# A mixture-of-experts convolution: router products as guests in the projection's PSUM bank, an unrolled program, the expert sum in halves, new orders

**Profile.** How to read it: one execution, slowest core, us unless ns; L and a number is a source line. 1 busy time by engine, 2 the same in 40 slices (tenths; PEclk the granted TensorE clock), 3 DMA queues, 4 the chain that set the end, 5 groups by cost and what they waited for, 6 DMA issues and landing times.

```text
span 1900.2 us, 30171 instructions
## 1 busy us (share of the span) xinstructions
PE 1808.1 (95%) x9636; PEld 747.5 (39%) x9636; DVE 1492.6 (79%) x1348; ACT 1569.8 (83%) x1634; POOL 1288.0 (68%) x948
## 2 busy tenths in 40 slices
PE   4799999999999999999999999999999999999998
PEld 1243433433434434334433344333343343444443
DVE  0787788788778877787887788778878878878886
ACT  4888888888888887888888888888888888888884
POOL 1667676777667677676766766767677667767774
PEclk9899999999999999999999999999999999999999
DMA  7365665655646655556646566465565565565454
GB/s 264 120 223 176 230 208 194 226 194 204 230 169 217 225 204 199 207 208 233 204 167 232 204 207 238 164 228 205 191 232 193 202 234 200 173 226 186 152 202 152
DMA packets 133935, 385.95 MB, mean 203 GB/s; under 512 B 14864, under 2 KB 14864, under 8 KB 125584
## 3 DMA queue, kind: packets, MB, share of 16 engines
q1 hardware_dynamic: 133776, 383.94, 58.1%
HBM read 182.55 MB, written 67.11 MB: 131 GB/s over the span
## 4 chain that ended last, share of the span: by engine, by line
PE 91%; DMA 2%; issue 2%; ACT 2%; DVE 2%; SPq 0%; ACTq 0%; DVEq 0%
PE mm L815 23%; PE mm L870 23%; PE mm L883 22%; PE mm L829 17%; PE mm L852 6%; DMA h2s<-sconv_out 1%; DVE out_d L754 1%; DMA x_sum<-x 1%; DVE acc L744 1%; ACT sconv_out L649 1%; DMA sel<-experts 0%; ACT x_sum L557 0%; ACT prod L609 0%; ACT h_rows L589 0%; ACT h L589 0%
## 5 line engine op out<-in xcount | busy, mean ns | idle before, releaser
L441 POOL TENSOR_TENSOR part_sum<-part_sum,prod 128x1008 f32<-128x1008 f32 (+3 forms) x512 | 1189.8, 2324 | 478.4 <-ACT prod L609 461.2
L744 DVE SCALAR_TENSOR_TENSOR acc<-h,sel,acc 128x1008 f32<-128x1008 f32 (+3 forms) x1024 | 1251.3, 1259 | 38.5 <-ACT acc L619 25.8
L609 ACT ACTIVATE prod<-h,sel 128x1008 f32<-128x1008 f32 (+3 forms) x512 | 561.9, 1122 | 4.4 <-POOL part_sum L441 4.4
L815 PE MATMUL mm<-x_d,sel 128*128 128x512 f32 x1024 | 466.8, 599 | 22.6 <-DVE out_d L754 18.3
L870 PE MATMUL mm<-h,proj_w 128*128 128x512 f32 x1024 | 450.0, 592 | 0.4 <-DVE x_d L767 0.4
L815 PEld LDWEIGHTS mm<-x_d,sel 128*128 128x128 f32 x1024 | 193.9, 191 | 266.9 <-issue 171.2
L870 PEld LDWEIGHTS mm<-h,proj_w 128*128 128x128 f32 x1024 | 193.4, 190 | 246.7 <-issue 218.8
L589 ACT ACTIVATE h<-mm,sel 128x1024 f32<-128x1024 f32 x192 | 230.6, 1201 | 68.6 <-PE mm L815 67.9
L883 PE MATMUL mm<-out_s,pw_s 128*128 128x512 f32 x512 | 247.1, 605 | 0.8 <-ACT sconv_out L649 0.8
L883 PE MATMUL mm<-out_d,pw_s 128*128 128x512 f32 x512 | 240.6, 592 | 0.0
L754 DVE SCALAR_TENSOR_TENSOR out_d<-x_d,gate_sum,mm 128x1024 f32<-128x1024 f32 x64 | 81.9, 1280 | 156.4 <-PE mm L870 156.4
(11 more groups left out here) (60 smaller groups left out, 750.2 us busy)
## 6 DMA issues: line engine op xcount, KB each, us to landing
x_slot<-xs SPq DMA_DIRECT2D x64, 1024.0 KB, 5.2
h_slot<-h_rows SPq DMA_DIRECT2D x256, 256.0 KB, 6.1
x_sum<-x SPq DMA_DIRECT2D x64, 512.0 KB, 5.8
x_d<-x SPq DMA_DIRECT2D x64, 512.0 KB, 6.0
h2s<-sconv_out SPq DMA_DIRECT2D x128, 256.0 KB, 4.3
h<-conv_out SPq DMA_DIRECT2D x128, 256.0 KB, 3.8
x_res<-x SPq DMA_DIRECT2D x64, 512.0 KB, 7.0
out<-x_res SPq DMA_DIRECT2D x64, 512.0 KB, 4.2
```

The lines of the kernel that those rows point to most:

```text
L441: nc.gpsimd.tensor_tensor(total, total, prod[:, (n - 1) % PRODS, rows, x0:x1], ALU.add).then_inc(pool_add, 1)
L609: nc.scalar.activation(dst[:, r0 - ROWS * c:r1 - ROWS * c, x0:x1], h[:, POOL_BLOCK, r0 + dy:r1 + dy, x0 + dx:x1 + dx], ACT.Copy, scale=wei ...
L744: nc.vector.scalar_tensor_tensor(dst, src, w, dst, ALU.mult, ALU.add).then_inc(dve_tap[b], 1)
L815: mmul = nc.tensor.matmul(ps[:, HALF * n:HALF * (n + 1)], weights(par, b // 2, X_EXP + P * (b % 2), P), x_d[:, par, ROWS * c + ROWS // 2 * ...
```

**Starting point.**

- median of 3 runs: 1901.19 us (1898.72 to 1902.95)
- profiled execution, its time / its span: 1901.98 us / 1900.2 us
- TensorE (PE) busy: 1808.1 us, 95%
- ScalarE (ACT) busy: 1569.8 us, 83%
- VectorE (DVE) busy: 1492.6 us, 79%
- GpSimd (POOL) busy: 1288.0 us, 68%
- weight loads of TensorE (PEld, overlap PE): 747.5 us, 39%
- expert sum, one eviction of 128 x 1024 by VectorE: 1280 ns, 64 of them
- mean share of the DMA queue of data: 58.1%
- chain that ended last, TensorE's share: 91%

**Task.**

```python
h = silu(dwconv3(x_s, sw_dw) * sbn1_s + sbn1_b)
out_s = silu(conv1x1(h, sw_pw) * sbn2_s + sbn2_b)
g = mean(x_d, axis=(2, 3))
g = silu(g @ rw1.T + rb1)
probs = softmax(g @ rw2.T + rb2)
topw, topi = top_k(probs, 2)          # gate: the two weights, zero elsewhere
def expert(we, s1, b1, wd, s2, b2, wp, s3, b3):
    h = silu(conv1x1(x_d, we) * s1 + b1)          # 128 -> 256 channels
    h = silu(dwconv3(h, wd) * s2 + b2)
    return conv1x1(h, wp) * s3 + b3 + x_d         # 256 -> 128
out_d = sum over e of gate[b, e] * expert_e(x_d)
out = conv1x1(concat([out_s, out_d]), pw) * bn_s + bn_b + x
```

**Patch.** The router product and the logits of all but the first two images lose their turns: they are written into half 0 of the buffer that a projection has just been given, the projection multiplies half 1 first, and begins half 0 when the guests have been read. The expert sum is read by halves, half 1 first. The hardware loops are gone, all 64 steps are laid out, and every wait is on a constant. All five orders are new, with other lags. CENTERS holds both blocks, so the branch of tap for t == 0 is not reached.

```diff
-PE_ORDER = (("spw", -2), ("expand", 1, 1), ("expand", 2, 1), ("proj", -2), ("router", 9), ("expand", 3, 2),
-            ("expand", 0, 1), ("sconv", -1), ("logit", 7), ("conv", -1), ("final", 0, -2), ("final", 1, -2))
+PE_ORDER = (("expand", 1, 1), ("expand", 2, 1), ("spw", -3), ("sconv", -2), ("final", 1, -3), ("expand", 3, 1),
+            ("final", 0, -3), ("expand", 0, 0), ("conv", -1), ("router", 7), ("logit", 6), ("proj", -2))
+ACT_ORDER = (("expert", 0, -2), ("expand", 0, 0), ("center", 0, -1), ("silu", 5), ("hidden", 7), ("conv", 0, -1),
+             ("prod", 6, -1), ("conv", 1, -1), ("prod", 7, -1), ("prod", 8, -1), ("prod", 0, 0), ("expert", 1, -1),
+             ("expand", 1, 2), ("expand", 2, 2), ("prod", 1, 0), ("shared_out", -2), ("center", 1, 0),
+             ("shared_hidden", 0, -1), ("prod", 2, 0), ("shared_hidden", 1, -1), ("prod", 3, 0), ("expert", 2, -1),
+             ("expand", 3, 2), ("prod", 4, 0), ("sum", 8), ("prod", 5, 0))
+DVE_ORDER = (("tap", 1, 7, 1), ("tap", 1, 8, 1), ("tap", 0, 2, 1), ("invert", 0, 7), ("invert", 1, 6),
+             ("proj", 1, 0), ("proj", 0, 0), ("tap", 0, 3, 1), ("place", 8), ("tap", 0, 4, 1), ("tap", 0, 5, 1),
+             ("tap", 0, 6, 1), ("tap", 1, 1, 2), ("tap", 0, 7, 1), ("final", 1, 0), ("tap", 1, 2, 2),
+             ("tap", 0, 8, 1), ("tap", 1, 3, 2), ("final", 0, 0), ("tap", 1, 4, 2), ("tap", 1, 5, 2),
+             ("compare", 9), ("tap", 1, 6, 2), ("tap", 0, 1, 2))
+SP_ORDER = (("unshuffle_conv", -1), ("load_res", -2), ("load_sum", 8), ("fill_slots", 0), ("fetch", 6),
+            ("store", 0, -3), ("load_slots", 0), ("load_xd", 5), ("unshuffle_sconv", -1), ("store", 1, -2))
+AHEAD = {"router": 9, "logit": 8}
+def guest(name, k):
+    return k >= AHEAD[name]
...
-            with eng.Fori(0, laps) as lap:
-                for k in range(first, first + PAIR):
-                    step(k, lap)
+            for k in range(-max(lags), STEPS - min(lags)):
+                step(k)
...
-            "proj": lambda k: (dve_outd, k + 1),
+            "proj": lambda k: (dve_outd, 2 * (k + 1)),
...
+        def small(name, k):
+            return mm[plan[("proj", k - AHEAD[name]) if guest(name, k) else (name, k)][0]]
...
+            def expert_sum(k, half):
...
+                dve.wait_ge(pe_proj, 2 * k + 2 - half)
...
+                nc.vector.scalar_tensor_tensor(out_d[:, cols], x_d[:, par, rows, :].rearrange("p y w -> p (y w)"),
+                                               gate_sum[:, par, :], mm[plan[("proj", k)][0]][:, cols],
                                                ALU.mult, ALU.add).then_inc(dve_outd, 1)
...
-            def proj(k, lap):
+            def proj(k):
                 par = (k // CHUNKS) % 2
                 ps = mm[plan[("proj", k)][0]]
...
+                guests = [(name, k + ahead) for name, ahead in AHEAD.items() if last_chunk(k + ahead) and k + ahead < STEPS]
+                for name, last in guests:
+                    if name == "router":
+                        router(last)
                     else:
+                        logits(last)
+                pe.wait_ge(pool_route, N_POOL * (k // CHUNKS + 1))
+                for half in (1, 0):
+                    if half == 0:
+                        for guest_of in guests:
+                            pe.wait_ge(*drain[guest_of[0]](guest_of[1]))
+                    cols = slice(HALF * half, HALF * (half + 1))
+                    for b in range(BLOCKS):
+                        if b == PE_BLOCK:
+                            pe.wait_ge(h2n_in, 16 * TROWS * (k + 1))
+                        else:
+                            pe.wait_ge(act_h2[b], k + 1)
+                        src = h2[:, b, cols]
...
+                    mmul.then_inc(pe_proj, 1)
```

More of the change, by code:

```diff
@@ L114, in last_chunk @@
     return k % CHUNKS == CHUNKS - 1
[L117 to L121, removed]
+def guest(name, k):
+    return k >= AHEAD[name]
 def plan_psum():
     order = [("bias", 0)]
-    start, _, _, end = span_of(PE_ORDER)
+    lags = [item[-1] for item in PE_ORDER]
+    start, end = -max(lags), STEPS - min(lags)
     for k in range(start, end):
         for *name, lag in PE_ORDER:
-            if 0 <= k + lag < STEPS and (name[0] not in ("router", "logit") or last_chunk(k + lag)):
+            if 0 <= k + lag < STEPS and (name[0] not in AHEAD or last_chunk(k + lag) and not guest(name[0], k + lag)):
                 order.append((*name, k + lag))
@@ L216, in moe_conv_kernel @@
         act_warm = sem("act_warm")
[L217 to L264, removed]
-            with eng.Fori(0, laps) as lap:
-                for k in range(first, first + PAIR):
-                    step(k, lap)
[L268 to L272, removed]
+        xd_in = [[sem(f"xd_in{p}{c}") for c in range(CHUNKS)] for p in range(2)]
@@ new lines, in moe_conv_kernel @@
+        xsum_in = [sem(f"xsum_in{s}") for s in range(2)]
+        xres_in = [sem(f"xres_in{s}") for s in range(2)]
+        xslot_in = sem("xslot_in")
+        hslot_in = sem("hslot_in")
+        h2n_in = sem("h2n_in")
+        h2sn_in = sem("h2sn_in")
+        sel_in = [sem(f"sel_in{p}") for p in range(2)]
+        st_d = [[sem(f"st_d{p}{c}") for c in range(CHUNKS)] for p in range(2)]
+        st_s = [sem(f"st_s{s}") for s in range(2)]
+        pe_expand = [sem(f"pe_expand{b}") for b in range(BLOCKS)]
@@ new lines, in moe_conv_kernel @@
+        pe_conv = sem("pe_conv")
+        pe_sconv = sem("pe_sconv")
+        pe_spw = sem("pe_spw")
+        pe_proj = sem("pe_proj")
+        pe_final = [sem(f"pe_final{m}") for m in range(2)]
+        pe_router = sem("pe_router")
+        pe_logit = sem("pe_logit")
+        act_h = [sem(f"act_h{b}") for b in range(BLOCKS)]
+        act_prod = sem("act_prod")
+        act_h2 = [sem(f"act_h2{b}") for b in range(BLOCKS - 1)]
+        act_conv = sem("act_conv")
+        act_sconv = sem("act_sconv")
@@ new lines, in moe_conv_kernel, with run @@
+        act_outs = sem("act_outs")
+        act_sum = sem("act_sum")
+        act_hid = sem("act_hid")
+        act_zsilu = sem("act_zsilu")
+        pool_route = sem("pool_route")
+        pool_add = sem("pool_add")
+        act_center = [sem(f"act_center{b}") for b in range(TAP_BLOCKS)]
+        dve_tap = [sem(f"dve_tap{b}") for b in range(TAP_BLOCKS)]
+        dve_outd = sem("dve_outd")
+        dve_out = [sem(f"dve_out{m}") for m in range(2)]
+        dve_route = sem("dve_route")
+        def run(order, step):
+            lags = [item[-1] for item in order]
+            for k in range(-max(lags), STEPS - min(lags)):
+                step(k)
@@ L275, in per_pair, with present @@
+        def present(k):
+            return 0 <= k < STEPS
         def per_pair(k): return 16 * (k // PAIR + 1)
@@ L278, in adds, with taps @@
         def adds(k, n): return (NT - 1) * k + n
-        def taps(k, t): return (NT - 1) * k + t
+        def taps(b, k, t): return (NT - 1) * k + t if b in CENTERS else NT * k + t + 1
         plan = plan_psum()
@@ L343, in fill_slots @@
                     sp.sem_inc(sp_passed, 1)
-                sp.wait_ge(act_h[PE_BLOCK], due(act_h[PE_BLOCK], later + 1, lap))
+                sp.wait_ge(act_h[PE_BLOCK], later + 1)
                 sp.sem_inc(sp_passed, 1)
                 if k >= 1:
-                    sp.wait_ge(pe_conv, due(pe_conv, k, lap))
+                    sp.wait_ge(pe_conv, k)
                     sp.sem_inc(sp_passed, 1)
@@ L388, in fetch_experts, with store @@
                                  ).then_inc(sel_in[par], 16)
-            def store(k, m, lap):
+            def store(k, m):
                 c, par = k % CHUNKS, (k // CHUNKS) % 2
-                sp.wait_ge(dve_out[m], due(dve_out[m], k + 1, lap))
+                sp.wait_ge(dve_out[m], k + 1)
                 sp.sem_inc(sp_passed, 1)
-                dst = out[image(k, lap), P * m:P * (m + 1), ROWS * c:ROWS * (c + 1), :]
+                dst = out[k // CHUNKS, P * m:P * (m + 1), ROWS * c:ROWS * (c + 1), :]
                 if m == 0:
@@ L437, in add, with route @@
                 total = part_sum[:, k % 2, rows, x0:x1]
-                pool.wait_ge(act_prod, due(act_prod, prods(k, n), lap))
+                pool.wait_ge(act_prod, prods(k, n))
                 if n > 1:
-                    pool.wait_ge(pool_add, due(pool_add, adds(k, n - 1), lap))
+                    pool.wait_ge(pool_add, adds(k, n - 1))
                 nc.gpsimd.tensor_tensor(total, total, prod[:, (n - 1) % PRODS, rows, x0:x1], ALU.add
                                         ).then_inc(pool_add, 1)
-            def route(k, part, lap):
+            def route(k, part):
                 i_static = k // CHUNKS
@@ L459, in route @@
                 if part not in (0, 4, 8, 9, 12, 16):
-                    pool.wait_ge(pool_route, due(pool_route, done + part, lap))
+                    pool.wait_ge(pool_route, done + part)
                 if part == 0:
@@ L481, in route @@
                         last = (i_static - 1) % 2
```

(158 more changed lines are left out.)

246 lines of the change are left out of this document (116 added, 130 removed).

**Predicted.** The prediction took TensorE to set the time, busy 1808.1 of 1900.2 us, so only about 92 us of idle time could be won. Its sum was 1901 - 39 - 12 + 2 = 1852 us, between 1838 and 1874 us.

**After the run.** Change in run time: -1.8%.

The changed kernel takes 1866.98 us (1865.54 to 1868.45) against 1900.22 us (1898.72 to 1902.95) of the kernel before beside it: a ratio of 0.9824, 95% interval 0.9807 to 0.9841, or 33 us less. The profiled executions span 1863.7 and 1900.2 us.

A forecast was written before the change was run, and what follows sets the result against it.

The forecast's parts named there:

- loop: At the loop's turn on TensorE, four waits called issue, 4.3 us in all, were to go.
- short turns: In the steady part, TensorE's waits behind the logits' turns (21.2 us) and the router's turns (18.3 us) were to go.
- what comes back in the new orders: Of the 43.8 us of steady waits, 5 us were expected back as new small waits in the tight orders.
- start: At the start, 12 us of 21.0 us counted as won: second router product, shared pointwise product and h_rows waits.
- end: At the end, finals one step later and the last waiting for a pointwise product's eviction: 2 us lost.
- The strongest way to the other side: VectorE's final evictions under a single expansion slip 1 us in each of 64 steps: about 1915 us; chance of slower 0.04.

**Why the prediction was right, and which terms were not.**

The direction and the range held: 1852 us (1838 to 1874) was forecast, 1866.98 us measured against 1900.22 us before. The largest part is the one that was named: a product of 1 or 4 columns in a turn of its own gives no cover to the eviction of the group before it. So TensorE waited 1.1 to 1.6 us behind the logits and behind the router in 14 images each, 39.5 us in all, and the changed kernel no longer has these waits. With the loops laid out and nothing else changed, the step with the logits took 1.94 us and the one with the router 1.64 us more than a plain step, one with neither; in the changed kernel, where both are guests of the projection's buffer, they add 0.31 and 0.28 us.

For the router product, runs show it. Putting it alone back into a turn of its own in the changed kernel cost 12.5 us (1879.44 against 1866.98 us), and its step was 1.11 us over a plain one. Making it alone a guest in the old orders, together with the expert sum in halves, gave 14.4 us (1869.86 against 1884.28 us with the loops laid out alone); no run has the halves alone in the old orders. For the logits the step lengths and the waits alone speak: every run that gave them a turn of their own in the new orders or made them a guest in the old ones also moved the compare that reads them and stalled on that.

The net gain has another look. Laying out the loop alone brought 16 of the 33 us (1884.28 against 1900.43 us). The other 17 us are what the short turns gave, less what longer steps took back. And the kernel with the old orders, no loop and the router alone as a guest, at 1869.86 us, is within 3 us of the changed one: by the step lengths the logits as guests save 14 x (1.94 - 0.31) = 22.8 us there, and the longer plain steps of the new orders take 21.2 us back.

Where the 36.5 us between the two profiled spans come from, by steps (from one shared convolution to the next). The middle stage is the kernel before with its loops laid out and nothing else changed:

| part | forecast us | measured us |
|---|---|---|
| loop: 1803.48 to 1788.65 us between first and last convolution | -4 | -14.8 |
| short turns: 14 x 1.94 + 13 x 1.64 = 48.5 us become 14 x 0.59 = 8.3 us | -39.5 | -40.2 |
| what comes back in the new orders: 59 x 0.36 us | +5 | +21.2 |
| start: first convolution 1.2 us later, first step 31.54 to 26.50 us | -12 | -3.8 |
| end: last three steps 70.1 to 71.3 us | +2 | +1.2 |
| sum | -49 | -36.4 |

- The term that failed most is the 5 us expected to "come back as new small waits in the tight orders". No such waits came: between 80 and 1797 us TensorE waits for nobody. 21 us came back as longer work: the new order sets the two convolutions of small tiles (64 rows by 32 columns) apart, and every plain step takes 28.13 instead of 27.77 us. Moving a final product between the two convolutions in the old order, with neither guests nor halves, gave the same 28.13 us; with the projection by halves and the convolutions together a plain step stayed at 27.77 us. The forecast took it that the large products stay as they are, and only idle time can change.
- The loop was sized by its four waits of 4.3 us in all that the profile calls issue (it shows nobody that was waited for). Laying it out brought 14.8 us between the convolutions: the steps at its turn were longer in other places too, and the waits behind router and logits were about 1.35 and 1.56 us inside the loop, 1.09 and 1.39 us in laid-out steps.
- The short turns came out at their size, but not as counted. Of the 48.5 us, 33.6 us are waits, less than the 39.5 us of the kernel before, since the waits are shorter in laid-out steps and one lies in the first step. The other 14.9 us are the turns' own work and its borders; of these 6.6 us went too, which the forecast left out. That 39.5 and 40.2 us agree so well is luck in part.
- At the start the expansions did begin earlier, at 26.50 instead of 30.07 us, without waiting for the second router product. But they wait 9.5 us for the expert weights there, and new waits of 3.1, 2.7 and 2.4 us follow, each for an eviction by ScalarE of an expansion or a convolution. The prediction said that the gain there is bounded, and still counted 12 us. This row is the least certain: with unchanged orders the first convolution came at 64.35 us with the loop and at 61.22 us without it.
- The strongest way to the other side, a slip of VectorE behind each final, did not occur: one wait of 1.1 us for a final's eviction is all that the trace shows.

So the mechanism of the largest part was right, and the sum was not precise: 16 us more came back than was counted and the start gave 8 us less, while the loop gave 11 us more. That the time stayed inside the range owes something to the errors having opposite signs, which is luck.

**What to carry to other kernels.**

With two buffers in strict turn, a tiny product costs the wait for its neighbour's eviction (here 1.1 to 1.6 us) and not only its own 0.3 to 0.4 us; let it borrow the buffer of a long group and fill the other half first. Its readers must find their place in order as well: in the runs that moved the compare, engines waited 8 to 11 us per image for it, for the routing ahead of it or for the placing behind it. When an order is searched for waits only, also compare the length of an undisturbed step before and after: work can grow without any wait being shown. And lay out the loop first, by itself: here that was half of the gain.

**What the runs showed of the hardware.**

A block of small-tile products between full-array groups costs more at its borders than inside. Two such blocks in a row start 2.57 us apart, one followed by full-array products takes 2.71 us; the full group before it takes 1.81 instead of 1.72 us, and the one behind it starts with 1.82 instead of 1.72 us. That is 0.33 us per border pair, near the 0.36 us that a step gained where one pair was added. The Trainium skill, in "TensorEngine Tiling (Array Packing)", section "Key Properties", says that changing the tiling mode drains TensorE; the trace agrees in kind, and the page gives no size.

A stall cost more than its wait. In the old orders with both products as guests, TensorE waited 7.7 us in the middle of a projection, its granted clock fell to 0.50 of full speed (1.2 GHz), and the second half took 6.54 us where the first, the same work, took 3.70 us.

The loop of the kernel before cost 14.8 us over four turns, of which the profile calls 4.3 us issue. The Trainium skill, in "Runtime: NRT & Kernel Launch", section "Instruction fetch mechanics", says that a taken branch out of the prefetched window stalls for a fetch. In the kernel before, waits called issue stood only at the loop's turn, which fits. But a kernel without a loop, the changed one with its two convolutions together, shows one such wait too (1.0 us), and no run here separates the fetch from the waits on register values.
